# 32-token linear attention with two full-height state products a tile, values spread by GpSimd, and local value products in pairs of units

## The edit

Local stage: the value products of two units run in turn, alternating between two column groups, once for each pair behind both turns; the turned probabilities have four buffers. Linear stage: for two of the three fills ScalarE copies the values out in one full-height pass, and GpSimd multiplies this copy with the chunk mask into the four blocks; level 4 keeps its four quarter-height copies. The states of a tile come from two products of all 128 rows with two chunks' columns each, which VectorE masks into increments and adds to the running state chunk by chunk. The carried products, and the first scores of the next tile, move behind all five levels, and the second half of the division moves into the next tile.

```diff
@@ -119,12 +119,14 @@
         v9l = take(NB * NC1 * NH * DE).rearrange("p (w h e) -> p w h e", w=NB * NC1, h=NH)
         NPB = 7
         prob = [take(512) for _ in range(NPB)]
-        probT = [take(512) for _ in range(2)]
+        probT = [take(512) for _ in range(2)] + AT[2:4]
         rowmax = take(4 * 4).rearrange("p (u h) -> p u h", u=4)
         lrec = take(2 * NH).rearrange("p (u h) -> p u h", u=2)
         pos[0] = mark
         KF.append(as_keys(take(keys_)))
         V9.append(as_vals(take(vals_)))
+        Vc = [take(4 * P).rearrange("p (l n) -> p l n", n=P) for _ in range(2)]
+        inc = [take(2 * LV * SC * DE).rearrange("p (l c n) -> p l c n", c=2, n=SC * DE) for _ in range(2)]
         SB = take(NSB * LV * SC * DE).rearrange("p (s l n) -> p s l n", s=NSB, l=LV)
         den = take(3 * LV * NH).rearrange("p (s l h) -> p s l h", s=3, l=LV)
         quo = take(LV * P).rearrange("p (l n) -> p l n", l=LV)
...
@@ -368,19 +371,21 @@
                 m.then_inc(c_T, 1)
 
             def values(u):
+
                 j, g = divmod(u, 4)
-                e.wait_ge(c_PT, u + 1)
+                e.wait_ge(c_PT, u + 2)
                 if g == 0 and j >= 2:
                     e.wait_ge(c_loc, j - 1)
                 if u == 4:
                     e.wait_ge(b_w5, 2)
                 for hh in range(4):
                     for c in range(SC):
-                        o = (4 * c + hh) * DE
-                        m = e.matmul(PS[32 * g:32 * g + 32, 6 + j % 2, o:o + DE],
-                                     probT[u % 2][:, hh * P + CQ * c:hh * P + CQ * c + CQ],
-                                     v9l[:, 2 * j + c // 2, 4 * g + hh, :], start=True, stop=True, skip_group_check=True)
-                m.then_inc(c_O, 1)
+                        for i in range(2):
+                            o = (4 * c + hh) * DE
+                            m = e.matmul(PS[32 * (g + i):32 * (g + i) + 32, 6 + j % 2, o:o + DE],
+                                         probT[(u + i) % 4][:, hh * P + CQ * c:hh * P + CQ * c + CQ],
+                                         v9l[:, 2 * j + c // 2, 4 * (g + i) + hh, :], start=True, stop=True, skip_group_check=True)
+                m.then_inc(c_O, 2)
 
             e.wait_ge(cb_ready, 3)
             e.wait_ge(b_klT, NQ)
@@ -399,11 +404,11 @@
                     e.wait_ge(b_w5, 1)
                     combined("v")
                 turn(u)
-                if u >= 1:
-                    values(u - 1)
+                if u % 2 == 1 and u >= 3:
+                    values(u - 3)
                 if u >= NU - 3 and u < NU - 1:
                     prep_pe(e, 0, u - (NU - 3))
-            values(NU - 1)
+            values(NU - 2)
 
         def local_dve(e):
             def normalise(j):
@@ -459,9 +464,9 @@
 
             def copy_back(u):
                 e.wait_ge(c_T, u + 1)
-                if u >= 2:
-                    e.wait_ge(c_O, u - 1)
-                e.activation(probT[u % 2], PS[:, 4 + u % 2, :], ACT.Copy).then_inc(c_PT, 1)
+                if u >= 4:
+                    e.wait_ge(c_O, u - 3)
+                e.activation(probT[u % 4], PS[:, 4 + u % 2, :], ACT.Copy).then_inc(c_PT, 1)
 
             for u in range(NU):
                 e.wait_ge(c_sub, u + 1)
@@ -520,12 +525,14 @@
                     e.wait_ge(c_add, NU - 2)
                 else:
                     e.wait_ge(d_kT, 2 * j)
+            elif i == 4 and j > 0:
+                e.wait_ge(d_kT, 2 * j + 1)
+            elif i == 4 or (i == 3 and j > 0):
+                e.wait_ge(d_vd, j + 1)
             elif j == 0 and i > 1:
-                e.wait_ge(d_v9, SC * (i - 1))
-            elif j > 0 and i < 4:
-                e.wait_ge(d_v9, SC * (3 * j + i))
+                e.wait_ge(d_vc, i - 1)
             elif j > 0:
-                e.wait_ge(d_kT, 2 * j + 1)
+                e.wait_ge(d_vc, 2 * j + i)
             if i == 3:
                 e.wait_ge(d_phi, j + 1)
             if i < 3:
@@ -549,18 +556,39 @@
                 n, l0 = len(FILLS[i]), FILLS[i][0]
                 kv = bank[:, 0:256 * n].rearrange("p (l a n) -> p l a n", a=2, n=P)
                 if i == 0:
-                    if j < 2:
-                        e.wait_ge(v9_ones, j + 1)
-                    else:
+                    if j >= 2:
                         e.wait_ge(d_av, LV * (j - 1))
+                        e.wait_ge(d_v9, 2 * (j - 1))
                     if j > 0:
                         e.wait_ge(d_phi, j)
                 e.activation(ephi[:, l0 * P:(l0 + n) * P].rearrange("p (l n) -> p l n", n=P), kv[:, :, 0, :], ACT.Exp)
                 e.activation(KF[j % 2][:, 1, l0:l0 + n, :], kv[:, :, 0, :], ACT.Relu).then_inc(d_e, 1)
-                for c in range(SC):
-                    r = slice(CQ * c, CQ * c + CQ)
-                    e.activation(V9[j % 2][r, c, l0:l0 + n, :].rearrange("p l (h e) -> p l h e", e=DE)[:, :, :, 0:DH],
-                                 kv[r, :, 1, :].rearrange("p l (h e) -> p l h e", e=DH), ACT.Copy).then_inc(d_v9, 1)
+                if i < 2:
+                    if j < 2 and i == 0:
+                        e.wait_ge(c_loc, NT * j)
+                    e.activation(Vc[j % 2][:, l0:l0 + n, :], kv[:, :, 1, :], ACT.Copy).then_inc(d_vc, 1)
+                else:
+                    if j < 2:
+                        e.wait_ge(v9_ones, j + 1)
+                    for c in range(SC):
+                        r = slice(CQ * c, CQ * c + CQ)
+                        m = e.activation(V9[j % 2][r, c, l0:l0 + n, :].rearrange("p l (h e) -> p l h e", e=DE)[:, :, :, 0:DH],
+                                         kv[r, :, 1, :].rearrange("p l (h e) -> p l h e", e=DH), ACT.Copy)
+                    m.then_inc(d_vd, 1)
+
+        def spread(e, j, i):
+
+            e.wait_ge(d_vc, 2 * j + i + 1)
+            if i == 0:
+                if j >= 2:
+                    e.wait_ge(d_av, LV * (j - 1))
+                else:
+                    e.wait_ge(v9_ones, j + 1)
+            l0 = FILLS[i][0]
+            v = Vc[j % 2][:, l0:l0 + 2, :].rearrange("p (c l) (h e) -> p c (l h) e", c=1, e=DH)
+            q4 = quart[:, :].rearrange("p (c n e) -> p c n e", n=1, e=1)
+            e.tensor_tensor(V9[j % 2][:, :, l0:l0 + 2, :].rearrange("p c l (h e) -> p c (l h) e", e=DE)[:, :, :, 0:DH],
+                            v.to_broadcast([P, SC, 2 * NH, DH]), q4.to_broadcast([P, SC, 2 * NH, DH]), ALU.mult).then_inc(d_v9, 1)
 
         def prep_dve(e, j):
 
@@ -576,16 +604,20 @@
             return PS[:, bk, 0:(b - a) * SC * GE].rearrange("q (l c n) -> q l c n", c=SC, n=GE)
 
         def linear_pe(e):
-            def state(j, c):
-                k = SC * j + c
+            def state(j, ph):
+
+                k = 2 * j + ph
                 if k > 0:
-                    e.wait_ge(d_Sb, k)
-                r = slice(CQ * c, CQ * c + CQ)
+                    e.wait_ge(d_M, k)
+                if ph == 0:
+                    e.wait_ge(d_v9, 2 * j + 2)
+                    e.wait_ge(d_vd, j + 1)
                 for l in range(LV):
                     for g in range(4):
-                        m = e.matmul(PS[32 * g:32 * g + 32, 6, GE * l:GE * (l + 1)],
-                                     KF[j % 2][r, 1, l, 32 * g:32 * g + 32], V9[j % 2][r, c, l, GE * g:GE * (g + 1)],
-                                     start=(j % (NT // NB) == 0 and c == 0 and l == 0), stop=True, skip_group_check=True)
+                        m = e.matmul(PS[32 * g:32 * g + 32, 6, 2 * GE * l:2 * GE * (l + 1)].rearrange("p (c n) -> p c n", c=2),
+                                     KF[j % 2][:, 1, l, 32 * g:32 * g + 32],
+                                     V9[j % 2][:, 2 * ph:2 * ph + 2, l, GE * g:GE * (g + 1)],
+                                     start=(l == 0), stop=True, skip_group_check=True)
                 m.then_inc(d_st, 1)
 
             def scores(j, l):
@@ -648,18 +680,18 @@
                         prep_pe(e, j + 1, l)
                     if l + 1 < LV:
                         scores(j, l + 1)
-                    if l == 3:
-                        carried(j, 0)
-                    if l < SC:
-                        state(j, l)
+                    if l == 0:
+                        state(j, 0)
+                    values(j, l)
+                    if l == 1:
+                        state(j, 1)
                     if l >= 3 and j + 1 < NT:
                         prep_pe(e, j + 1, l)
-                    values(j, l)
-                    if l + 1 == LV:
-                        if j + 1 < NT:
-                            e.wait_ge(d_kT, 2 * j + 4)
-                            scores(j + 1, 0)
-                        carried(j, 1)
+                carried(j, 0)
+                carried(j, 1)
+                if j + 1 < NT:
+                    e.wait_ge(d_kT, 2 * j + 4)
+                    scores(j + 1, 0)
 
         def masks_dve(e):
 
@@ -678,19 +710,27 @@
 
 
         def linear_dve(e):
-            def state(j, c):
```

(120 more changed lines are left out.)

## The program it belongs to

```python
def local_attention(q, k, v, window):
    scores = jnp.einsum('bhqd,bhkd->bhqk', q, k) * scale
    mask = (cols <= rows) & (cols > rows - window)
    scores = jnp.where(mask[None, None], scores, -1e+30)
    probs = jax.nn.softmax(scores, axis=-1)
    return jnp.einsum('bhqk,bhkd->bhqd', probs, v)
...
# chunked_causal_linear_attention: phi(x) = elu(x) + 1, state s_kv carried over the chunks
def step(carry, inp):
    s_kv, s_k = carry
    qc, kc, vc = inp
    kv_c = jnp.einsum('bhcd,bhce->bhcde', kc, vc)
    kv_scan = jnp.cumsum(kv_c, axis=2)
    out = jnp.einsum('bhcd,bhde->bhce', qc, s_kv) + jnp.einsum('bhcd,bhcde->bhce', qc, kv_scan)
    norm = jnp.sum(qc * s_k[:, :, None, :], axis=-1, keepdims=True) + jnp.sum(qc * jnp.cumsum(kc, axis=2), axis=-1, keepdims=True)
    out = out / jnp.maximum(norm, EPS)
    return ((s_kv + kv_c.sum(axis=2), s_k + kc.sum(axis=2)), out)
...
local_out = local_attention(q, k_loc, v_loc, min(local_window, N))
glob = chunked_causal_linear_attention(q, k, v, chunk=chunk_size)
for lvl in range(num_levels):                       # blocks of 2, 4, 8, 16 tokens
    k_lvl = causal_block_mean(k, block) @ haar_Wk[lvl].T
    v_lvl = causal_block_mean(v, block) @ haar_Wv[lvl].T
    glob = glob + scale_w[lvl] * chunked_causal_linear_attention(q, k_lvl, v_lvl, chunk=chunk_size)
```

## The kernel as it stood

| what | value |
| --- | --- |
| median of 3 runs | 981.74 us (974.54 to 990.21) |
| profiled execution, its span | 988.97 us, 987.2 us |
| busy: PE, PEld, DVE, ACT, POOL | 677.1, 524.8, 565.7, 370.3, 340.1 us |
| local stage, 62 to about 277 us: PE busy of 100 to 140 us | 34.76 of 40 us, granted clock 0.50 |
| linear stage, about 285 to 555 us: PE busy of 370 to 421 us | 42.21 of 51 us, granted clock 0.83 |
| the same stretch: DVE, ACT, POOL busy | 24.15, 18.99, 11.57 us |
| GpSimd, 128x512 tensor-tensor in the local stage (x64) | 1040 ns of one |
| rest, from 560 us | the change leaves it as it is |

### Profiler output for the unedited kernel

The page is one execution under the profiler, slowest core; times in us unless marked ns, Lnnn a source line. Parts: engine busy times, 40 slices in busy tenths (PEclk is TensorE's granted clock), DMA queues, the critical chain, the costliest instruction groups (busy, mean ns, idle before and its releaser), DMA issues.

```text
span 987.2 us, 31573 instructions
## 1 busy us (share of the span) xinstructions
PE 677.1 (69%) x13984; PEld 524.8 (53%) x13984; DVE 565.7 (57%) x1166; ACT 370.3 (38%) x947; POOL 340.1 (34%) x393
## 2 busy tenths in 40 slices
PE   5899999999988878787887978988430000000486
PEld 2788888888865656666665664647400000000374
DVE  6453333433224444444454367336799899999876
ACT  4542322323253424343333131113665545444034
POOL 5544333332211213130101100130257878787420
PEclk9875555555568798888878778999765555555587
DMA  5100000000000000000000000400000000000001
GB/s 167 21 5 11 1 13 2 2 12 2 13 2 5 5 15 5 8 12 4 5 4 5 3 1 1 87 1 1 2 0 0 1 0 0 1 0 0 2 1 43
DMA packets 11976, 11.35 MB, mean 11 GB/s; under 512 B 5424, under 2 KB 9520, under 8 KB 11712
## 3 DMA queue, kind: packets, MB, share of 16 engines
q1 hardware_dynamic: 11840, 9.33, 3.9%
HBM read 6.15 MB, written 1.08 MB: 7 GB/s over the span
## 4 chain that ended last, share of the span: by engine, by line
PE 57%; DVE 15%; issue 15%; ACT 8%; POOL 4%; DMA 1%; SPq 0%; DVEq 0%; POOLq 0%
PE PS L380 11%; PE PS L534 6%; PE PS L367 6%; PE PS L353 6%; ACT arena L562 3%; PE PS L632 3%; PE PS L602 3%; PE PS L787 2%; PE PS L586 2%; PE PS L618 2%; PE PS L311 2%; PE PS L800 2%; PE PS L538 2%; DVE arena L1337 1%; PE PS L801 1%
## 5 line engine op out<-in xcount | busy, mean ns | idle before, releaser
L1004 PE MATMUL PS<-arena 64*64 64x8 f32 x112 | 8.4, 256 | 196.6 <-DVE arena L1389 192.7
L380 PEld LDWEIGHTS PS<-arena 128*32 128x32 f32 x2048 | 108.9, 151 | 19.7 <-issue 19.7
L424 DVE TENSOR_TENSOR arena<-PS,C 128x512 f32<-128x512 f32 x64 | 43.8, 686 | 129.2 <-PE PS L353 129.2
L450 POOL TENSOR_TENSOR arena<-arena 128x512 f32<-128x512 f32 x64 | 66.5, 1040 | 147.6 <-DVE arena L433 145.7
L1121 ACT ACTIVATE arena<-arena 128x128 f32<-128x128 f32 x256 | 81.8, 390 | 94.7 <-DVE arena L1345 94.7
L700 DVE TENSOR_TENSOR arena<-PS,tri 128x512 f32<-128x512 f32 x80 | 55.3, 691 | 106.8 <-PE PS L602 106.4
L380 PE MATMUL PS<-arena 128*32 128x9 f32 x2048 | 114.9, 200 | 0.0
L1004 PEld LDWEIGHTS PS<-arena 64*64 64x64 f32 x112 | 7.1, 213 | 199.4 <-DVE arena L1357 194.2
L464 ACT ACTIVATE arena<-PS 128x512 f32<-128x512 f32 x64 | 38.2, 597 | 161.1 <-PE PS L367 161.0
L1207 POOL TENSOR_TENSOR arena<-arena 128x1024 f32<-128x1024 f32 x32 | 75.2, 2349 | 42.1 <-DVE arena L1345 42.1
L750 POOL TENSOR_TENSOR arena<-arena 128x256 f32<-128x256 f32 x16 | 11.6, 723 | 218.1 <-DVE arena L724 218.1
(11 more groups left out here) (250 smaller groups left out, 1474.2 us busy)
## 6 DMA issues: line engine op xcount, KB each, us to landing
W<-wpack SPq DMA_DIRECT2D x1, 2532.5 KB, 11.3
arena<-arena SPq DMA_DIRECT2D x128, 16.0 KB
arena<-carry_in SPq DMA_DIRECT2D x4, 512.0 KB, 8.2
X<-x SPq DMA_DIRECT2D x4, 256.0 KB, 3.6
out<-X SPq DMA_DIRECT2D x4, 256.0 KB, 2.3
C<-cpack SPq DMA_DIRECT2D x1, 273.0 KB, 5.7
wkv<-wkT SPq DMA_DIRECT2D x2, 32.0 KB, 10.8
wkv<-wvT SPq DMA_DIRECT2D x2, 32.0 KB, 6.3
```

What stands on the lines that cost most here:

```text
L380: m = e.matmul(PS[32 * g:32 * g + 32, 6 + j % 2, o:o + DE], probT[u % 2][:, hh * P + CQ * c:hh * P + CQ * c + CQ], v9l[:, 2 * j + c // 2, ...
L450: e.tensor_tensor(s, s, rowmax[:, u % 4, :].rearrange("p (h o) -> p h o", o=1).to_broadcast([P, 4, P]), ALU.subtract).then_inc(c_sub, 1)
```

## Forecast, written ahead of the run

It took TensorE to bound the local stage and the chain from a key product to ScalarE and back the linear one; 981.7 - 54 (local) - 28 (linear) = 900 us, range 835 to 930.

## On the chip

Faster: a run takes 17.3% less time than it did.

The kernel after takes 811.7 us (805.36 to 813.43) against 982.79 us before: ratio 0.8271, 95% interval 0.8195 to 0.8347.

| stretch | before | after | saved |
| --- | --- | --- | --- |
| up to the linear stage's first mask | 285.8 us | 153.7 us | 132.1 us |
| first to last mask | 260.5 us | 215.7 us | 44.8 us |
| from the last mask | 440.9 us | 442.2 us | -1.3 us |

The account below looks back on a forecast made before the run.

Parts of the forecast that it names:

- 54 us were forecast: Local stage: two column groups in turn save 1.8 us less a pair over about 31 pairs, 54 us.
- Value passes in turn cost half: Local stage: a value pass waits for the one before in its column group; two groups in turn should halve the price.
- The saving of 1.8 us a pair: Local stage: value products in turn take 1.8 us off a pair of 7.76 us, with the clock at 0.50.
- The clock: Local stage: the open term; the sum kept it at 0.50, though denser work could hold it up.
- the other case: Local stage: denser work holds the clock up, a pair near 3.7 us, the kernel near 835 us; chance 3 in 10.
- The 3.7 us: Local stage: time of a pair if the clock stays up, against 4.49 us before it fell.
- The linear stage: about 28 us forecast: Linear stage: 2.4 us a tile saved on ScalarE's quarter-height copies, net 1 to 2.5 us, 28 us over 16 tiles.
- Exposure at the tile's end: Linear stage: VectorE's added products and additions stand ahead of the carried products, about 1 us a tile exposed.
- GpSimd "has time": Linear stage: GpSimd has time for the spreading, about 2 us each.

## Review

### Why the prediction was wrong: the direction held, the clock and the linear stage did not

The main cause of the measured 171 us is the local stage: it lost 132 us where 54 us were forecast, because the value products of two units in turn cost half as much and the clock then stayed at 1.00 (2.4 GHz) instead of falling to 0.50 (1.2 GHz). With the local part of the change alone the kernel took 861.9 us, ratio 0.875. The other 45 us come from the linear stage, nearly all through the smaller number of instructions that TensorE is given.

- **Value passes in turn cost half: right.** The forecast argued from the linear stage's products, which go to four column groups, that a pass waits for the one before in its own group. 64 passes take 1.12 us in turn; one unit behind the other they take 2.02 us at full clock and 3.33 us at half. The saving of 1.8 us a pair was meant for the half clock, and no run has passes in turn there.
- **The clock: the step that failed.** The sum kept the local stage at 0.50 and gave the other case 3 in 10, with 3.7 us a pair and 835 us, which was also the end of the range; the clock stayed at 1.00 and the pair takes 3.23 us. The 3.7 us had no working: 4.49 us less half of the 2.22 us of value passes in it is 3.38 us. Before the change the clock fell while half of every pair's 4.49 us (two times 1.11 us) were value passes, and did not rise again in the stage. TensorE was not idle there: from 100 to 140 us it multiplied for all 40.00 us, and the 34.76 us that the table ahead gives are its weight loads. With the second unit's passes behind the first's instead of in turn, all else the same, the clock was 0.50, a pair 7.27 us and the kernel 931.3 us; with the old passes and five more warming products a pair the clock held and the kernel took 916.4 us; with the change but without its warming product the clock held as well (814.2 us). So in the kernel after it was the passes in turn that held it. Of the 4.53 us that a pair lost, 3.27 us go to the clock (7.76 against 4.49 us at full clock before), 0.35 us to the grouping (4.14 us with the second unit's passes behind the first's, at full clock) and 0.91 us to the passes in turn. The trace ahead showed both levels for the same work; pricing the likeliest case at the lower one took a level that the change itself moves for a given.
- **The linear stage: about 28 us forecast, 45 us measured, for another reason.** The forecast saved 2.4 us a tile of ScalarE's quarter-height copies, which stood in the chain of waits. Full-height copies and the spread by GpSimd, without the new states, gave at most 10 us; with the new states, putting the quarter-height copies back changed nothing (814.4 us). What bounded the stage, before the change too, was the stream of instructions to TensorE: gaps of 1.0 to 1.4 us before the change stand 128 passes (256 instructions) apart, 3.7 us from one to the next, in the middle of groups that wait for nothing, and most of them end 1.25 to 1.6 us after a transfer on the instruction queue has landed. The new states take 80 passes a tile instead of 160, which is 10 blocks of 256 instructions for 16 tiles (the page counts 110 blocks before, 100 after), some 37 us of the 45. Putting 80 passes of a single column back into each tile cost some 39 us; state products of a quarter of the height in the same number cost the same as full ones (815.9 us); keeping the clock up without taking passes away gave some 4 us, within the noise. The prediction put the stage's bound on the way from a key product to ScalarE and back, and did not count TensorE's passes; "issue" (a wait for nothing that the profile shows) had 15% of the chain before, and was not asked about. Whether the order of the products has a small share of its own was not separated; moving the next scores between the carried products made no difference.
- **Exposure at the tile's end, 1 us forecast: not seen.** In the kernel after, TensorE's carried products waited for the added VectorE steps once from 165 to 370 us, for 0.3 us.
- **GpSimd "has time": true, but not the whole price.** Its spread slows VectorE: the key step on SBUF takes up to 2.56 us instead of 0.82, and an addition of two SBUF operands 0.63 us on average where it takes 0.35 us without the spread beside it. In the kernel after this is hidden (the spread on ScalarE gave 817.5 us, no difference). It isn't once passes are fewer: with one state product for all four chunks and two additions ahead of the last mask the kernel took 851.1 us beside GpSimd and 803.0 us with the spread on ScalarE.

The Trainium skill, "Runtime: NRT & Kernel Launch", section "Instruction fetch mechanics", states that an engine's instructions are refilled in blocks of 256 and that crossing a block is mostly hidden. The block size agrees with the 128 passes here; the cost does not: it was 1.0 to 1.4 us a block where TensorE ran short passes. The Trainium skill, "SBUF — State Buffer", section "Who interferes with whom", states that a VectorE instruction with two SBUF inputs contends with a GpSimd instruction that reads SBUF; 923 against 351 ns for the same addition, on average with the spread on GpSimd and on ScalarE, agrees.

### What to carry to other kernels

Count TensorE's instructions in each stage as well as its busy time: where long "issue" gaps stand a fixed number of passes apart, as they did here, try fewer and wider products first; here work taken from ScalarE gave nothing that could be told from noise. A stage that runs at the lower clock should be priced at both levels when a change makes its products denser, and small products into one column group should take turns with those of another. Before work moves to GpSimd, see which VectorE steps with two SBUF operands run beside it.

### What the runs showed of the hardware

- TensorE's instructions came in blocks of 256 (128 passes) that followed each other by 3.5 to 3.8 us in the linear stage's traces before the change and after; runs of 32 passes within such a block went at 11 to 15 ns a pass. With 80 one-column passes added to each tile, 24 of 26 long gaps ended 1.25 to 1.6 us after an instruction transfer of 16.4 KB had landed, and the next transfer started 1.1 us (median) after the gap's end and took 1.06 us.
- The local stage is not held by this. Without its warming product a pair takes 3.17 us for 104 passes, 3.9 us for 128, so TensorE's own work fills the time of a block; from 62 to 136 us the chain has only three waits, of 0.06 to 0.40 us.
- With one state product for all four chunks and the spread on GpSimd, TensorE waited up to 3.2 us a tile for VectorE's mask and the granted clock was 0.83 from 165 to 370 us; with the same products and the spread on ScalarE it was 0.97.
